# Causal masks of the row maxima: added by the Vector engine for units of one head, by the Tensor engine for units of several, with one pass's item table laid out anew

## The chip, the cores and the metric

One core of a Trainium2 chip runs the whole program. The metric is device time in microseconds (us) of one execution; the time of a kernel is the median of its runs.

## The reference, cut to what matters

The program is a four-layer model on an input of 32 batches of 512 tokens with 256 channels: attention (16 heads, one key and value head shared by all), a recurrent cell with a gated output, attention again (16 heads, each with its own keys and values), and the cell again. Each layer normalises its input and adds its output to it. The attention is the part that matters here:

```python
att = jnp.einsum('bthd,bsd->bhts', q, k) * scale
att = jnp.where(causal[None, None], att, -jnp.inf)   # a token sees itself and earlier ones
att = jax.nn.softmax(att, axis=-1)
y = jnp.einsum('bhts,bsd->bthd', att, v)
```

The kernel computes the softmax with the maximum of each row subtracted. So for every head and every query it needs the largest masked score, before it can take exponentials.

## The kernel before, in words

The engines are PE (TensorE, matmuls; PEld are its weight loads), DVE (VectorE), ACT (ScalarE), POOL (GpSimd), and SP, which issues the transfers.

There are two passes over the 32 batches: pass A does the first attention and the gates of the cell, pass B the second attention and the gates of the second cell. A last stage adds the cell's output row by row. Each pass is a software pipeline of steps. One step does the exponentials of batch b, the second half of the row maxima of batch b (and the first half of batch b+1), and projections, normalisations, gates and stores of batches b-1 to b+2. Steps 2 to 29 of each pass are one loop; the steps before and after it, in which some items are missing, are unrolled and fill and drain the pipeline.

The heads are taken in 4 groups of 4. A group has 11 score units in a fixed order, `MAX_UNITS`: four units of one head with 512 keys, four of one head with 384 keys, two units of two heads with 256 keys, and one unit of four heads with 128 keys. So a step has 44 units, 32 of them of one head, and 64 head blocks in all.

For the maxima of a unit, `scores_max` on PE multiplies queries and keys (line 985: `ks,qs` into a bank of `ps_max`, 512 columns at most) and then, for each head, adds the triangular mask into the last 128 columns by a second matmul, the identity times the mask (line 987: `neg_mask,ident_b`). `take_max` on DVE reduces the bank to one negated maximum per head and row (line 758, `neg_max`). There are two banks, so PE waits before a unit until DVE has taken the unit two before it (`max_taken`). When a group's 11 units are taken, PE transposes the maxima (items m0 to m3, line 1038), ACT and DVE split them into a high and a low bf16 part (`max_high`, `max_low`, lines 615 and 766), and SP writes the parts into two more rows of `qs` (items d0 to d3), so that the score matmul for the exponentials (`scores_exp`, line 998) subtracts the maximum by itself. ACT takes the exponentials (line 623), POOL zeroes the masked triangle (line 505), and PE multiplies with the values (line 1013). Line 921 is the helper by which every projection and gate is made, three float32 passes for each product.

The order of the work on each engine is written out by hand in `TABLES`, one table for each pass and engine: at unit u of the step, the engine first does the unit's own work (exponentials; on DVE the maximum) and then the items listed under u. On PE an `x` in the list is one `scores_max` unit. Semaphores, counted for each item, do the rest; an engine that comes to an item whose inputs are missing waits there with all that stands behind it.

At the end of each pass the last state of the cell is multiplied with a weight (items bias0 and bias1 on PE), DVE adds the row `bo_sb` (line 895) and keeps the sum in `c_bias`. In pass A the first half of `c_bias` also holds keys and values (`kv_sb`).

Of the kernel before, what the change touches and what calls it, by code (L numbers as in the profile page):

```python
# [11 lines left out]
P = 128  # L12
# [9 lines left out]
NEG = -1e30  # L22

# [55 lines left out]
for _items, _off in (("lx0 lx1 lx2 lxr lx3 lx4 xT0 xT1 load hload b0 b1 t0 t1 r0 r1 x2st", 2),  # L79
# [154 lines left out]
def build(nc, x, wts, cols, bo_rows, out):  # L234
    ctx = ExitStack()
    with ctx:
# [52 lines left out]
        neg_max = sb("neg_max", [P, GROUPS, 4, TB])  # L289
# [7 lines left out]
        neg_mask = sb("neg_mask", [P, P], BF16)  # L297
        col = sb("col", [P, 8])
        bo_sb = sb("bo_sb", [P, C])
# [13 lines left out]
        c_start, bias_stored, bias_loaded = sem("c_start"), sem("bias_stored"), sem("bias_loaded")  # L313
# [41 lines left out]
        def _(sp):  # L355
            sp.dma_start(col[:, :], cols).then_inc(small_loaded, 16)
            sp.dma_start(bo_sb[:, :], bo_rows).then_inc(small_loaded, 16)
# [75 lines left out]

            steps(sp, pass_a, step)

# [5 lines left out]
            steps(sp, pass_b, step)  # L441

# [37 lines left out]
        def _(pool):  # L480
# [12 lines left out]
            pool.affine_select(out=neg_mask[:, :], in_=neg_mask[:, :], compare_op=ALU.is_ge, fill=NEG,  # L493
# [70 lines left out]
        def _(act):  # L564
            act.wait_ge(small_loaded, 32)
# [41 lines left out]
            def max_high(ph, n, w, g):  # L607

                if g == 0:
                    wait(act, ph, "m_loaded3", n, 0)  # L610
                else:
                    wait(act, ph, f"m_loaded{g - 1}", n, 32)
                use = f"m{g}"
                wait_full(act, w, use)
                act.activation(m_part[0][:, :], ps_w[0:4 * TB, w.slot(use), 0:P], ACT.Copy).then_inc(S["m_high"], 1)
# [73 lines left out]
        def _(dve):  # L689
# [63 lines left out]
            def take_max(ph, n, u):  # L753
# [3 lines left out]
                wait(dve, ph, "max_full", n, u + 1)  # L757
                dve.tensor_reduce(neg_max[:, u // NU, heads[0]:heads[0] + k, qb],  # L758
                                  ps_max[:, u % MAX_BANKS, 0:k * width].rearrange("p (h n) -> p h n", h=k),
# [362 lines left out]
```

## Time and profile before

| | |
|---|---|
| median of 3 runs | 4735.67 us (4735.67 to 4736.73) |
| the profiled execution | 4735.87 us, its span 4734.2 us |
| PE busy | 4424.4 us, 93% of the span |
| DVE busy | 3397.1 us, 72% |
| ACT busy | 2489.5 us, 53% |
| POOL busy | 1749.3 us, 37% |
| granted clock of PE, mean | 0.969 of full speed |

Busy is the time in which at least one instruction of the engine ran; matmuls are pipelined and their records overlap, so for PE the distance from one start to the next tells more than the duration. The idle time before an instruction is put down to whatever released it.

### The profile page before, as it was taken

To read this page: it belongs to the slowest core of one execution; us is meant where nothing else is said; L and a number is where in the kernel's file an instruction comes from. 1 tells how busy PE (TensorE), PEld (TensorE's weight loads), DVE (VectorE), ACT (ScalarE), POOL (GpSimd) and SP (SyncE) were. 2 spreads that over 40 slices of the span, in tenths; PEclk is the share of its full clock that TensorE was granted. 3 is DMA by queue.
4 is the path that set the end of the run, shared out by engine and by line. 5 is a ranking of instruction groups with operands and counts; after the bars stand their busy time and mean duration, and the time that the engine had idled before them with its cause. 6 is when DMAs were issued, how large, how long until landed. Compare 5 with 4: busy or idle time off the path is not lost.

```text
span 4734.2 us, 112070 instructions
## 1 busy us (share of the span) xinstructions
PE 4424.4 (93%) x33168; PEld 2912.3 (62%) x33168; DVE 3397.1 (72%) x7121; ACT 2489.5 (53%) x4963; POOL 1749.3 (37%) x3343
## 2 busy tenths in 40 slices
PE   5999999999999999997899999999999999999930
PEld 2666666666666666665466666666666666666620
DVE  6777777777777777773777777777777777777522
ACT  2555555555555555552455555555555555555511
POOL 2333333333333333332343443443443443444224
PEclk9999999999999999998899999999999999999965
DMA  3222222222222222221443343343343343443248
GB/s 89 72 72 83 67 80 75 71 83 66 80 75 71 83 66 80 75 63 55 125 116 108 112 122 106 106 127 107 106 124 105 112 121 101 116 117 102 66 169 277
DMA packets 357506, 467.17 MB, mean 99 GB/s; under 512 B 54192, under 2 KB 306224, under 8 KB 357424
## 3 DMA queue, kind: packets, MB, share of 16 engines
q1 hardware_dynamic: 357424, 466.15, 34.5%
q8 instruction: 43, 0.70, 0.1%
q14 instruction: 39, 0.32, 0.0%
HBM read 285.61 MB, written 178.26 MB: 98 GB/s over the span
## 4 chain that ended last, share of the span: by engine, by line
PE 91%; issue 4%; DVE 2%; POOL 2%; ACT 0%; DMA 0%; SPq 0%; POOLq 0%; ACTq 0%; DVEq 0%
PE ps_w L921 39%; PE ps_y L1013 14%; PE ps_max L985 13%; PE ps_exp L998 12%; PE ps_w L937 6%; PE ps_max L987 5%; PE ps_w L1038 1%; DVE neg_max L758 1%; PE ps_w L970 0%; POOL x_in L557 0%; POOL xn L557 0%; POOL x_res L557 0%; DMA ks<-scratch 0%; SPq L387 0%; DVE xn L744 0%
## 5 line engine op out<-in xcount | busy, mean ns | idle before, releaser
L758 DVE TENSOR_REDUCE neg_max<-ps_max 128x1 f32<-128x512 f32 (+3 forms) x2816 | 1750.5, 637 | 747.3 <-PE ps_max L987 735.9
L505 POOL TENSOR_SCALAR_AFFINE_SELECT probs<-probs 128x128 f32<-128x128 f32 (+2 forms) x2816 | 1129.8, 408 | 2121.6 <-ACT probs L623 2087.9
L623 ACT ACTIVATE probs<-ps_exp 128x512 f32<-128x512 f32 (+1 forms) x2816 | 1464.8, 560 | 642.6 <-PE ps_exp L998 436.7
L985 PE MATMUL ps_max<-ks,qs 96*128 96x512 bf16 (+3 forms) x4096 | 1077.4, 306 | 33.5 <-DVE neg_max L758 19.6
L998 PE MATMUL ps_exp<-qs,ks 98*128 98x512 bf16 (+3 forms) x4096 | 930.0, 302 | 1.4 <-ACT probs L623 1.4
L987 PE MATMUL ps_max<-neg_mask,ident_b 128*128 128x128 bf16 x4096 | 799.3, 222 | 0.0
L1013 PE MATMUL ps_y<-probs,v_sb 128*32 128x512 f32 (+3 forms) x8192 | 752.3, 445 | 3.2 <-POOL probs L505 3.1
L985 PEld LDWEIGHTS ps_max<-ks,qs 96*128 96x128 bf16 x4096 | 399.0, 98 | 477.0 <-DVE neg_max L758 205.8
L635 ACT ACTIVATE gate<-ps_w,col 128x512 f32<-128x512 f32 x384 | 262.7, 690 | 567.8 <-PE ps_w L921 567.8
L998 PEld LDWEIGHTS ps_exp<-qs,ks 98*128 98x128 bf16 x4096 | 335.7, 98 | 306.4 <-ACT probs L623 132.7
L987 PEld LDWEIGHTS ps_max<-neg_mask,ident_b 128*128 128x128 bf16 x4096 | 407.6, 100 | 69.2 <-issue 1.2
L519 POOL TENSOR_TENSOR ln_t<-ln_t,power 128x4 f32<-128x4 f32 x128 | 130.1, 1017 | 651.7 <-DVE ln_t L737 649.0
L921 PE MATMUL ps_w<-tT_h,wh 128*128 128x512 f32 x768 | 349.9, 456 | 3.2 <-DVE tT_l L750 3.2
L921 PE MATMUL ps_w<-c_h,wh 128*128 128x512 f32 x768 | 329.1, 429 | 0.0
L1013 PEld LDWEIGHTS ps_y<-probs,v_sb 128*32 128x32 f32 x8192 | 167.9, 108 | 248.5 <-issue 158.7
L921 PE MATMUL ps_w<-wh,tT_h 128*128 128x256 f32 x1024 | 307.5, 300 | 3.8 <-DVE tT_l L750 3.5
L921 PE MATMUL ps_w<-tT_l,wh 128*128 128x512 f32 x768 | 304.8, 397 | 0.0
L921 PE MATMUL ps_w<-c_l,wh 128*128 128x512 f32 x768 | 303.9, 396 | 0.0
L921 PE MATMUL ps_w<-tT_h,wl 128*128 128x512 f32 x768 | 303.9, 396 | 0.0
L921 PE MATMUL ps_w<-c_h,wl 128*128 128x512 f32 x768 | 303.5, 395 | 0.0
L921 PE MATMUL ps_w<-wl,tT_h 128*128 128x256 f32 x1024 | 286.9, 280 | 0.0
L921 PE MATMUL ps_w<-wh,tT_l 128*128 128x256 f32 x1024 | 286.7, 280 | 0.0
(111 smaller groups left out, 6832.7 us busy)
## 6 DMA issues: line engine op xcount, KB each, us to landing
scratch<-parts SPq DMA_DIRECT2D x576, 128.0 KB
qs<-scratch SPq DMA_DIRECT2D x256, 192.0 KB, 3.0
qs<-scratch SPq DMA_DIRECT2D x256, 128.0 KB, 3.0
x_dram<-x_new SPq DMA_DIRECT2D x64, 512.0 KB, 4.6
ks<-scratch SPq DMA_DIRECT2D x128, 192.0 KB, 3.5
x_in<-x_dram SPq DMA_DIRECT2D x40, 512.0 KB, 4.4
x_res<-x_dram SPq DMA_DIRECT2D x40, 512.0 KB, 4.0
x_in<-x SPq DMA_DIRECT2D x32, 512.0 KB, 4.6
```

What stands on the lines that cost most here:

```text
L505: pool.affine_select(out=pr, in_=pr, compare_op=ALU.is_ge, fill=0.0, base=0, pattern=[[0, k], [1, P]], channel_multiplier=-1).then_inc(S[" ...
L519: pool.tensor_tensor(ln_t[i][:, 2, :], ln_t[i][:, 1, :], power[:, :], ALU.pow).then_inc(S[name], 1)
L623: act.activation(probs[:, P_AT[u], 0:used], ps_exp[:, E_AT[u], 0:used], ACT.Exp)\
L635: act.activation(gate[:, g, m, :], ps_w[:, w.slot(use), :], ACT.Tanh, bias=col[:, 2 * g + m:2 * g + m + 1], scale=0.5 if g < 2 else 1.0)\
L758: dve.tensor_reduce(neg_max[:, u // NU, heads[0]:heads[0] + k, qb], ps_max[:, u % MAX_BANKS, 0:k * width].rearrange("p (h n) -> p h n", h= ...
L921: ins = pe.matmul(dst, a, b, start=first and i == 0, stop=last and i == n - 1)
L937: ins = pe.transpose(bank[:, b * P:(b + 1) * P], src[:, b, k * P:(k + 1) * P], ident[:, :])
L985: pe.matmul(bank, qs[0:ROWS, 4 * g + j, qb * P:(qb + 1) * P], ks[0:ROWS, 4 * g if ph.shared else 4 * g + j, 0:width], start=True, stop=False)
L987: ins = pe.matmul(bank[:, width - P:width], ident_b[:, :], neg_mask[:, :], start=False, stop=True)
L998: ins = pe.matmul(ps_exp[:, E_AT[u], i * width:(i + 1) * width], ks[0:ROWS + 2, 4 * g if ph.shared else 4 * g + j, kb * P:(kb + 1) * P], q ...
L1013: ins = pe.matmul(ps_y[32 * j:32 * j + 32, T - width:T], v_sb[:, kb, g, v:v + 32], probs[:, P_AT[g * NU + unit], i * width:(i + 1) * width ...
L1038: filled(pe.transpose(claim(w, use)[0:4 * TB, 0:P], neg_max[:, g, :, :].rearrange("p h b -> p (h b)"), ident[:, :]), w, use)
```

## The change

- PE: in `scores_max`, a unit of one head is the one matmul of queries and keys, and no mask matmul follows. Units of two and four heads keep theirs. In a step 32 of the 64 mask matmuls go.
- DVE: in `take_max`, a unit of one head is a `tensor_tensor_reduce`: it adds the mask to the bank, writes the masked scores back into the bank in PSUM, and gives the maximum as a second output. Before it stand a register move, a wait on a constant that is long met, and the wait for the unit. Units of several heads keep `tensor_reduce`, now without the negation.
- The mask tile is 512 columns wide instead of 128: zeros, and the triangle in the last 128. The maxima are kept unnegated (`row_max`); the sign is turned when they are split, by ACT's scale and by a DVE instruction of another kind in place of the subtraction.
- To make room, `bo_sb` goes. SP loads the row into all of `c_bias` at the end of each pass, four transfers after the last item of the pass, and DVE adds the matmul's result to it, two instructions of 512 elements in place of four of 256.
- The table of pass B is laid out anew for all engines; that of pass A is unchanged.

```diff
 # take_max, DVE
-                wait(dve, ph, "max_full", n, u + 1)
-                dve.tensor_reduce(neg_max[:, u // NU, heads[0]:heads[0] + k, qb],
-                                  ps_max[:, u % MAX_BANKS, 0:k * width].rearrange("p (h n) -> p h n", h=k),
-                                  AX.X, ALU.max, negate=True).then_inc(S["max_taken"], 1)
+                if k > 1:
+                    wait(dve, ph, "max_full", n, u + 1)
+                    dve.tensor_reduce(row_max[:, u // NU, heads[0]:heads[0] + k, qb],
+                                      ps_max[:, u % MAX_BANKS, 0:k * width].rearrange("p (h n) -> p h n", h=k),
+                                      AX.X, ALU.max).then_inc(S["max_taken"], 1)
+                    return
+                full = dve.to_reg(ph.val("max_full", n, u + 1))
+                dve.wait_ge(consts, 3 + GROUPS)
+                dve.wait_ge(S["max_full"], full)
+                bank = ps_max[:, u % MAX_BANKS, 0:width]
+                dve.tensor_tensor_reduce(out=bank, in0=bank, in1=neg_mask[:, T - width:T], scale=1.0, scalar=LOWEST,
+                                         op0=ALU.add, op1=ALU.max,
+                                         accum_out=row_max[:, u // NU, heads[0], qb:qb + 1])\
+                    .then_inc(S["max_taken"], 1)
 # scores_max, PE
-                    pe.matmul(bank, qs[0:ROWS, 4 * g + j, qb * P:(qb + 1) * P],
-                              ks[0:ROWS, 4 * g if ph.shared else 4 * g + j, 0:width], start=True, stop=False)
-                    ins = pe.matmul(bank[:, width - P:width], ident_b[:, :], neg_mask[:, :], start=False, stop=True)
+                    ins = pe.matmul(bank, qs[0:ROWS, 4 * g + j, qb * P:(qb + 1) * P],
+                                    ks[0:ROWS, 4 * g if ph.shared else 4 * g + j, 0:width], start=True,
+                                    stop=len(heads) == 1)
+                    if len(heads) > 1:
+                        ins = pe.matmul(bank[:, width - P:width], ident_b[:, :], neg_mask[:, T - P:T], start=False,
+                                        stop=True)
 # max_high, ACT, and max_low, DVE
-                act.activation(m_part[0][:, :], ps_w[0:4 * TB, w.slot(use), 0:P], ACT.Copy).then_inc(S["m_high"], 1)
+                act.activation(m_part[0][:, :], ps_w[0:4 * TB, w.slot(use), 0:P], ACT.Copy, scale=-1.0)\
+                    .then_inc(S["m_high"], 1)
-                dve.tensor_tensor(m_part[1][:, :], ps_w[0:4 * TB, w.slot(use), 0:P],
-                                  m_part[0][:, :], ALU.subtract).then_inc(work_free[w.slot(use)], 1)
+                dve.scalar_tensor_tensor(out=m_part[1][:, :], in0=ps_w[0:4 * TB, w.slot(use), 0:P], scalar=-1.0,
+                                         in1=m_part[0][:, :], op0=ALU.mult, op1=ALU.subtract)\
+                    .then_inc(work_free[w.slot(use)], 1)
 # SP: the row bo, at the start of the program before, at the end of each pass after
-            sp.dma_start(bo_sb[:, :], bo_rows).then_inc(small_loaded, 16)
+            def load_bo():
+                for b in range(TB):
+                    sp.dma_start(c_bias[:, b, :], bo_rows).then_inc(bo_loaded, 16)
             steps(sp, pass_a, step)
+            wait_freed(sp, Bank("A", NB - 2), OFF["v1"], "v0", "v1")
+            load_bo()
...
             steps(sp, pass_b, step)
+            wait(sp, pass_b, "hb_sum", NB - 1, 2)
+            load_bo()
 # DVE, end of each pass
+                dve.wait_ge(bo_loaded, 16 * TB * (1 if ph.shared else 2))
                 for i, use in enumerate(BIAS):
                     wait_full(dve, w, use)
-                    for b in range(2):
-                        ins = dve.tensor_tensor(c_bias[:, 2 * i + b, :], ps_w[:, w.slot(use), b * C:(b + 1) * C],
-                                                bo_sb[:, :], ALU.add)
-                    ins.then_inc(work_free[w.slot(use)], 1)
+                    half = c_bias[:, 2 * i:2 * i + 2, :].rearrange("p b c -> p (b c)")
+                    dve.tensor_tensor(half, ps_w[:, w.slot(use), :], half, ALU.add).then_inc(work_free[w.slot(use)], 1)
 # TABLES["B"], PE's rows (those of the other engines are laid out anew too)
-        "PE": {1: "p3.2 p3.3 x m1 x", 2: "y3 x q0 x", 3: "yT0 x", 5: "x k0 x", 6: "x", 7: "yT1",
-               8: "x x p0.0 x o0 o1", 9: "v0 q1", 10: "x x v1 p0.1 m2", 12: "x p0.2 sT0 x sT1", 13: "x",
...
+        "PE": {0: "x", 1: "p3.2 m1 p3.3", 2: "x", 3: "x", 4: "y3 x q0 x yT0", 7: "x x", 8: "k0 x yT1",
+               9: "x p0.0 x o0 o1 q1", 10: "p0.1 x", 12: "v0 x v1 p0.2 x sT0 sT1 p0.3 x x",
...
```

## Rows read from the trace of the kernel before

**Rows 1.** The page, part 4: the chain that ended last, by line
```profile
PE ps_w L921 39%; PE ps_y L1013 14%; PE ps_max L985 13%; PE ps_exp L998 12%; PE ps_w L937 6%; PE ps_max L987 5%; PE ps_w L1038 1%; DVE neg_max L758 1%; PE ps_w L970 0%; POOL x_in L557 0%; POOL xn L557 0%; POOL x_res L557 0%; DMA ks<-scratch 0%; SPq L387 0%; DVE xn L744 0%
```
**Rows 2.** Busy time by stretch: length, busy of PE, PEld, DVE, ACT, POOL; clock
```profile
170.00:2070.00 1900.00, 1900.00 (x14541) 1235.32 (x14541) 1467.76 (x3178) 1082.80 (x2198) 678.18 (x1420) 1.00 0.27 75
2070.00:2300.00 230.00, 183.16 (x1161) 122.77 (x1159) 124.99 (x253) 86.22 (x165) 59.55 (x103) 0.86 0.27 78
2300.00:4270.00 1970.00, 1965.89 (x14861) 1315.84 (x14861) 1483.49 (x3081) 1093.36 (x2179) 808.20 (x1521) 1.00 0.40 112
```
**Rows 3.** Waits of PE, whole span: total us, times, longest
```profile
PE ps_max L985 <- DVE neg_max L758: 19.6, 27, 4.2
```
**Rows 4.** The mask matmuls of line 987 alone, by stretch: PE and PEld busy (count)
```profile
170.00:2070.00 1900.00, 358.01 (x1846) 182.19 (x1846) 1.00 0.27 75
2300.00:4270.00 1970.00, 345.30 (x1795) 177.44 (x1795) 1.00 0.40 112
```
**Rows 5.** PE in order of time, pass A: start us, duration us, instruction
```profile
1058.91 0.38 PE L985 MATMUL ps_max<-ks,qs 96*128 96x512 bf16 x1
1059.13 0.22 PE L987 MATMUL ps_max<-neg_mask,ident_b 128*128 128x128 bf16 x1
1059.19 0.38 PE L998 MATMUL ps_exp<-qs,ks 98*128 98x512 bf16 x1
...
1060.29 0.33 PE L985 MATMUL ps_max<-ks,qs 96*128 96x384 bf16 x1
```
**Rows 6.** PE in order of time, pass A: units ahead of line 921
```profile
1024.44 0.38 PE L985 MATMUL ps_max<-ks,qs 96*128 96x512 bf16 x1
...
1025.01 0.39 PE L921 MATMUL ps_w<-tT_l,wh 128*128 128x512 f32 x1
...
1028.13 0.38 PE L998 MATMUL ps_exp<-qs,ks 98*128 98x512 bf16 x1
...
1028.59 0.39 PE L921 MATMUL ps_w<-tT_l,wh 128*128 128x512 f32 x1
...
1031.82 0.33 PE L998 MATMUL ps_exp<-qs,ks 98*128 98x384 bf16 x1
...
1032.21 0.39 PE L921 MATMUL ps_w<-tT_l,wh 128*128 128x512 f32 x1
...
1035.29 0.34 PE L985 MATMUL ps_max<-ks,qs 96*128 96x384 bf16 x1
...
1035.81 0.40 PE L921 MATMUL ps_w<-tT_l,wh 128*128 128x512 f32 x1
```
**Rows 7.** PE in order of time: one-head masks directly ahead of line 921, first and last
```profile
1014.33 0.22 PE L987 MATMUL ps_max<-neg_mask,ident_b 128*128 128x128 bf16 x1
...
1060.45 0.22 PE L987 MATMUL ps_max<-neg_mask,ident_b 128*128 128x128 bf16 x1
...
3000.48 0.22 PE L987 MATMUL ps_max<-neg_mask,ident_b 128*128 128x128 bf16 x1
...
3061.66 0.22 PE L987 MATMUL ps_max<-neg_mask,ident_b 128*128 128x128 bf16 x1
```
**Rows 8.** DVE groups, 500 to 2200 us: shape, count, busy us, mean ns, idle before
```profile
L758 DVE TENSOR_REDUCE neg_max<-ps_max 128x1 f32<-128x512 f32 x399 | 261.8, 682 | 41.5 <-PE ps_max L987 41.5
...
L774 DVE SCALAR_TENSOR_TENSOR rest<-ps_w,parts 128x512 f32<-128x512 f32 x72 | 49.4, 686 | 59.0 <-ACT parts L585 55.8
...
L728 DVE TENSOR_TENSOR ln_t<-stats 128x4 f32<-128x4 f32 x49 | 7.8, 159 | 0.0
```
**Rows 9.** DVE in order of time, pass A: two units back to back
```profile
1058.78 1.29 DVE L758 TENSOR_REDUCE neg_max<-ps_max 128x1 f32<-128x512 f32 x2 [0.24 <-PE ps_max L987]
```
**Rows 10.** The end of pass A: SP's last store, DVE's second sum
```profile
2208.80 0.37 SPq L420 DMA_DIRECT2D ha_dram<-h_out  x1
...
2214.76 0.76 DVE L895 TENSOR_TENSOR c_bias<-ps_w,bo_sb 128x256 f32<-128x256 f32 x2 [1.48 <-PE ps_w L921]
```
**Rows 11.** Transfers, whole span: count, KB each, median us from issue to landing
```profile
qs<-scratch SPq DMA_DIRECT2D x256, 128.0 KB, 3.0
```

More of the change, by code:

```diff
@@ L22 @@
 NEG = -1e30
+LOWEST = -3e38
 Q_RUNS = ((0, 0, 3), (3, 0, 2), (5, 0, 1))
@@ L288, in build @@
         kv_sb = c_bias[:, 0:2, :].rearrange("p b c -> p (b c)")
-        neg_max = sb("neg_max", [P, GROUPS, 4, TB])
+        row_max = sb("row_max", [P, GROUPS, 4, TB])
         m_part = [sb(f"m_part{i}", [4 * TB, P], BF16) for i in range(2)]
@@ L296, in build @@
         ident_b = sb("ident_b", [P, P], BF16)
-        neg_mask = sb("neg_mask", [P, P], BF16)
+        neg_mask = sb("neg_mask", [P, TB * P], BF16)
         col = sb("col", [P, 8])
-        bo_sb = sb("bo_sb", [P, C])
         ps_exp = ctx.enter_context(nc.psum_tensor("ps_exp", [P, EXP_BANKS, 512], F32))
@@ L312, in build @@
         small_loaded, col_half = sem("small_loaded"), sem("col_half")
-        c_start, bias_stored, bias_loaded = sem("c_start"), sem("bias_stored"), sem("bias_loaded")
+        c_start, bo_loaded = sem("c_start"), sem("bo_loaded")
+        bias_stored, bias_loaded = sem("bias_stored"), sem("bias_loaded")
         c_loaded = [sem(f"c_loaded{i}") for i in range(XC)]
@@ L491, in _ @@
                                base=0, pattern=[[-1, P]], channel_multiplier=1).then_inc(consts, 1)
-            pool.affine_select(out=neg_mask[:, :], in_=neg_mask[:, :], compare_op=ALU.is_ge, fill=NEG,
+            pool.affine_select(out=neg_mask[:, T - P:T], in_=neg_mask[:, T - P:T], compare_op=ALU.is_ge, fill=NEG,
                                base=0, pattern=[[-1, P]], channel_multiplier=1).then_inc(consts, 1)
@@ L564, in _ @@
         def _(act):
-            act.wait_ge(small_loaded, 32)
+            act.wait_ge(small_loaded, 16)
             act.activation(col[:, 0:4], col[:, 0:4], ACT.Copy, scale=0.5).then_inc(col_half, 1)
@@ L1038, in item @@
                     filled(pe.transpose(claim(w, use)[0:4 * TB, 0:P],
-                                        neg_max[:, g, :, :].rearrange("p h b -> p (h b)"), ident[:, :]), w, use)
+                                        row_max[:, g, :, :].rearrange("p h b -> p (h b)"), ident[:, :]), w, use)
                 elif use == "lat":
```

28 rows, old and new, of the table TABLES are left out of this document.

## The prediction

> **What bounds the kernel now.** I read the chain that ended last, then the busy time by stretch, then PE's waits, then PE in order of time. In the chain the reader is to see that nearly every share belongs to PE, line 987 with 5% [rows 1]; 5% of 4734 us over the 4096 mask matmuls is 58 ns for each. In the stretches: from 170 to 2070 us and from 2300 to 4270 us PE is never idle, or for 4 us, at the full clock of 2.4 GHz, while DVE works 77% and 75% of the time [rows 2]. Over the whole span PE waited 27 times for DVE to take a maximum, 19.6 us in all [rows 3]; asked for 500 to 2000 us alone, the same view has no row, so these waits lie where a pass fills and drains. Hence two saturated stretches, 3870 us together, in which time is what PE's own instructions take from start to start. Between and around them PE waits for others, and its work counts for less.
>
> **What leaves PE.** Line 987 has 1846 instances in the first stretch and 1795 in the second [rows 4]; half of them follow units of one head, so 923 and 898 go, and 227 of the 2048 lie outside. The price of one depends on what follows.
> - Ahead of a bf16 matmul: the unit's matmul starts at 1058.91, the mask at 1059.13, the next at 1059.19 [rows 5]. The 512 columns take 0.22 us, the mask adds 0.06. Its weight load is covered by the matmul before.
> - Ahead of line 921: from the start of a 512-column unit with mask to the second matmul of line 921 it is 0.57 us; from a 512-column matmul of line 998, which has no mask and the same size, 0.46. With 384 columns it is 0.52 against 0.39 [rows 6]. So 0.11 and 0.13, taken as 0.12: the long float32 weight load does not fit behind 128 columns but does behind 512, and removing the mask gives that back too.
>
> In one step of pass A 7 of the 32 masks stand directly ahead of line 921, in one of pass B 8 [rows 7], which shows the first and the last of the 7 and of the 8. A step of A saves 7 x 0.12 + 25 x 0.06 = 2.34 us, 0.073 for each mask; one of B 8 x 0.12 + 24 x 0.06 = 2.40, 0.075. The stretches give 923 x 0.073 = 67.4 and 898 x 0.075 = 67.4 us. The other 227 are worth 17 us if all count and nothing if none does; PE's idle share between the stretches is 20% [rows 2], so I take half, 8.5. Sum 143 us.
>
> **What comes to DVE.** No row shows a `tensor_tensor_reduce`. A reduction of 512 takes 682 ns, and line 774, which reads a bank and a second operand like the new one, 686 for the same size [rows 8]: the streaming costs the same, and the lower bound is 0 more (a gain is excluded: as many elements pass). Back to back a unit advances DVE by 0.60 us (1.29 for two of 0.69) [rows 9], so some 85 ns of each duration overlap with the next. The second output, the maximum, comes after the last element; the nearest row is the smallest operation, 159 ns long [rows 8], or 75 ns of advance. Upper bound: all 159. I take 75, since I see no reason for a stop between the two outputs. The register move and the wait on a met constant run on the sequencer while the engine is busy with the instruction before; where DVE has idled they add at most what is in that upper bound.
>
> The Trainium skill, page "VectorE: DVE Perf Modes", section "Two Vector instructions with no wait between them", says that an operation that also writes out its accumulator is two instructions, the main one and a read of the accumulator. No run here shows it yet; by it the price is the smallest operation's and not zero, and by line 774 alone the stall term below would be 0 and the forecast 4593.
>
> What 75 ns does: 32 x 75 = 2.4 us a step, and DVE has 432 us of idle time over 28.9 steps in the first stretch (1846 / 64), 14.9 us a step [rows 2, 4]. The load fits. What counts is where units come close together. The tightest place I found in pass A: DVE's two units end at 1058.78 + 1.29 = 1060.07, and PE claims the bank of the second at 1060.29, 0.22 us later [rows 5, 9]. After the change PE comes two masks earlier, 0.12, and DVE is late by two prices, 0.15: short by 0.05 us. Behind DVE's late unit stand the split of the maxima and a bank that PE needs at once. For this and places like it I put 0.15 us a step in A, 4.3 us; for B, whose order is new, the same, 4.2. At 159 ns the same place is short by 0.22.
>
> The other edits of the DVE and ACT split exchange one instruction for one (256 of each) and cost nothing; their cover, if a few ns are added, is the same idle time.
>
> **Table of pass B.** I laid PE's new order beside the old. The instructions are the same but for the masks. What can differ is how often a float32 weight load stands behind a short bf16 matmul, at 0.05 to 0.07 us each: by my count of the two tables, mask-free, such neighbours differ by fewer than five. I take 0, with 0.3 us a step to both sides, 8 us. SP's `store`, `load`, `res` and `x2st` trade places, issues and all, past the writes of parts and maxima on the same queue; from 2450 to 4250 us the view of PE's waits is empty, so no transfer is late there now, and I price them at 0 and leave the rest to the second rival.
>
> **The ends of the passes.** SP's last store of pass A is issued at 2208.80; four more issues at about 0.45 us (the store's own is 0.37) end near 2211, and a 128 KB transfer lands about 3.0 us after its issue [rows 10, 11]: 2214. The second sum starts at 2214.76 [rows 10] and needs only its own 0.7 us, as before. Cost 0 to 2 us for both passes, taken as 1: DVE waits there with nothing else queued but the next pass's start. SP's own new waits are for banks and sums of earlier batches, long done; behind its four issues stand the next pass's loads, which wait for the last store to land anyway. The removed load at the start gains at most one issue, 0.4 us; left out. The wider zeroing of the mask is hidden by the weights' loading.
>
> **Sum.** 143 - 8.5 + (-1) = 134 us less than the profiled execution's 4735.9 (span 4734.2; the median of the runs, 4735.67, is the same within 0.2): 4602 us.
>
> **The rivals.**
> 1. DVE falls behind in the dense places. If a unit costs 159 ns or more over the reduction, the place above is short by 0.22 us and its neighbours too; at 0.4 to 0.9 us a step over 57 steps instead of 0.15, 14 to 43 us are given back: about 4630. For it: a second output that no row prices. Against: most idle times before DVE's units leave room, and 14.9 us a step is six times 2.4.
> 2. Pass B's new order stalls somewhere on each step and its gain goes: 4602 + 63 = 4665. For it: every item moved. Against: the order changes no amount of work.
> 3. Slower: the new operation streams at half speed, because it reads and writes the same bank or because the second output takes a port. A one-head unit then costs 0.53 us more at 512 and 0.40 at 384, 0.47 on average, 15 us a step. DVE's 50.8 us of work a step in A become 65.8, the length of a step now (1900 / 28.9), before any wait; with 2 to 3 us of waits that cannot be filled, A takes some 2.5 us a step more, B 1 (53.0 + 15 + 3.4 against 70.2): 29 x 2.5 + 28 = 100 us, 4835. It decides from about 0.4 us over the reduction. Against it: line 774 streams two operands at full speed, though not back into the bank. The Trainium skill, page "Vector Engine (DVE) Microarchitecture Reference", section "7. Points that are easy to get wrong", says that a scalar-tensor-tensor operation with two SBUF sources that are not bf16 halves its rate because no port is left for the accumulator; here one source is a bank and the other bf16, so by that rule this does not happen, and no run yet shows it.
>
> **How the numbers follow.** Forecast 0.62 (4585 to 4620); a fuller gain, with the ramps and B's order on the good side, 0.07 (143 + 8.5 + 8 = 160, 4576); rival 1 0.15; rival 2 0.07; rival 3 0.09. The range runs from 4572 to 4650, which leaves out rivals 2 and 3 and the tails. A measurement of this kernel tells about 0.2%, 10 us, from no change. Faster by more than that: all but rival 3 and a little of rival 2, 0.89; within it 0.02; slower 0.09.
>
> **What would show it.** Right: line 987 with 2048 instances; the two stretches still without idle PE, shorter by about 2.2 us a step; the unit's operation near 0.69 us, or up to 0.85 with its second output; few new waits of PE on line 758's successor. Wrong: a duration near 1.2 us, DVE at 95% and PE waiting for it on every step (rival 3); PE waits of some tenths of a us at the dense places (rival 1); pass A shorter and pass B not (rival 2).

## The result, and the profile after

The changed kernel takes 4617.55 us (median of 4 runs, 4612.44 to 4621.15) against 4735.81 before; the ratio is 0.9749, with a 95% interval of 0.9732 to 0.9766. The profiled execution took 4616.72 us, its span 4615.0. The forecast was 4602 within 4572 to 4650: the sign and the main mechanism (PE's masks) were right, what I said of DVE's price was right in size and not in kind, and of the 134 us that I had summed 118 came. The runs of the changed kernel spread by 0.2%; those of the kernel before spread by 0.02% here and by up to 0.2% beside the experiments.

The chain that ended last, by line; beside [rows 1] the mask matmul (line 1008 now) went from 5% to 3%:
```profile
PE ps_w L940 39%; PE ps_y L1035 15%; PE ps_max L1004 14%; PE ps_exp L1020 13%; PE ps_w L956 6%; PE ps_max L1008 3%; PE ps_w L1060 1%; POOL x_in L565 0%; POOL xn L565 0%; PE ps_w L989 0%; POOL x_res L565 0%; DVE wh L704 0%; DVE ps_max L776 0%; DVE wl L706 0%; ACT probs L632 0%
```
Busy time by stretch, columns as in [rows 2]; the stretches move up because pass A is shorter:
```profile
150.00:2000.00 1850.00, 1849.35 (x13631) 1184.15 (x13632) 1506.44 (x4109) 1078.48 (x2201) 664.48 (x1419) 1.00 0.28 77
2000.00:2230.00 230.00, 187.02 (x1145) 123.66 (x1144) 125.34 (x318) 88.15 (x172) 64.11 (x113) 0.85 0.27 75
2230.00:4140.00 1910.00, 1902.02 (x13927) 1249.27 (x13927) 1449.98 (x3970) 1100.92 (x2177) 769.37 (x1512) 1.00 0.42 116
```
PE is still saturated in both passes at the full clock, and DVE is at 81% and 76%. PE's waits for a maximum over the whole span went from 19.6 us [rows 3] to 25.2 in two rows, and asked for the middle of either pass alone the view still has no row; waits that are too short for it come up below:
```profile
PE ps_max L1004 <- DVE row_max L776: 23.1, 33, 4.1
PE ps_max L1004 <- DVE row_max L768: 2.1, 6, 0.5
```
The groups: the mask matmul has its 2048 instances (page), and on DVE (500 to 2200 us; mean ns of one behind the busy time) the new operation is two instructions:
```profile
L1008 PE MATMUL ps_max<-neg_mask,ident_b 128*128 128x128 bf16 x2048 | 345.7, 222 | 0.0
```
```profile
L776 DVE CUSTOM_DVE_ANT_0 ps_max<-ps_max,neg_mask 128x512 f32<-128x512 f32 x400 | 271.4, 704 | 36.2 <-PE ps_max L1004 32.7
L776 DVE CUSTOM_DVE_ANT_0 ps_max<-ps_max,neg_mask 128x384 f32<-128x384 f32 x399 | 221.8, 566 | 58.2 <-PE ps_max L1004 56.5
L776 DVE DVE_READ_ACCUMULATOR2_ANT row_max<- 128x1 f32 x798 | 111.9, 140 | 0.0
```
704 ns for 512 columns against 682 for the reduction [rows 8]: it streams about as fast as the reduction though it writes back into the bank it reads.

**Steps.** Since the passes repeat one step, I read the runs below by the length of a step: the mean distance, over 27 steps of each pass, between two executions of the branch that ends DVE's loop. Time is the median; the ratio is to the runs of the kernel before on the same chip.

| kernel | step of A, us | step of B, us | time, us | ratio, 95% interval |
|---|---|---|---|---|
| before | 65.80 | 70.35 | 4735.8 | |
| changed | 63.89 | 68.35 | 4617.6 | 0.9749, 0.9732 to 0.9766 |
| changed, run again | 63.91 | 68.36 | 4619.4 | 0.9753, 0.9740 to 0.9766 |
| e1: new table of B alone | 65.80 | 70.20 | 4727.9 | 0.9985, 0.9976 to 0.9994 |
| e2: changed, old table of B | 63.91 | 68.58 | 4624.0 | 0.9767, 0.9753 to 0.9780 |
| e3: no mask for one-head maxima | 63.71 | 68.20 | 4605.6 | 0.9726, 0.9710 to 0.9742 |
| e4: PE keeps all masks, DVE adds too | 65.89 | 70.57 | 4747.7 | 1.0027, 1.0018 to 1.0037 |
| e5a: 0.2 us more DVE work a unit | 64.55 | 68.65 | 4660.6 | 0.9844, 0.9827 to 0.9860 |
| e5b: 0.6 and 0.46 us more | 70.35 | 73.48 | 5000.8 | 1.0564, 1.0546 to 1.0581 |
| e6: an exp unit later in A | 63.87 | 68.36 | 4619.4 | 0.9756, 0.9743 to 0.9770 |
| e7: DVE adds in 512-column units only | 65.03 | 69.28 | 4682.8 | 0.9896, 0.9881 to 0.9911 |
| e8: DVE adds in all units | 63.44 | 71.62 | 4694.1 | 0.9919, 0.9905 to 0.9933 |
| e9: DVE adds in two-head units too | 63.10 | 70.31 | 4649.1 | 0.9818, 0.9805 to 0.9832 |
| e10: e9 with its code moved | 63.11 | 67.38 | 4572.4 | 0.9653, 0.9639 to 0.9666 |

### The profile page after: what moved, and what is told of

It reads as the page before. It is cut to its first block, busy times and chain, and to the rows that moved or that the text cites. A ratio compares the mean times of both kernels' runs of the same rounds, so it can differ in the third digit from the quotient of the medians.

```text
span 4615.0 us, 112499 instructions
## 1 busy us (share of the span) xinstructions
PE 4297.2 (93%) x31120; PEld 2782.0 (60%) x31120; DVE 3406.1 (74%) x9165; ACT 2494.3 (54%) x4963; POOL 1699.4 (37%) x3343
## 4 chain that ended last, share of the span: by engine, by line
PE 91%; issue 4%; POOL 2%; DVE 2%; DMA 1%; ACT 0%; SPq 0%; POOLq 0%; DVEq 0%; ACTq 0%
PE ps_w L940 39%; PE ps_y L1035 15%; PE ps_max L1004 14%; PE ps_exp L1020 13%; PE ps_w L956 6%; PE ps_max L1008 3%; PE ps_w L1060 1%; POOL x_in L565 0%; POOL xn L565 0%; PE ps_w L989 0%; POOL x_res L565 0%; DVE wh L704 0%; DVE ps_max L776 0%; DVE wl L706 0%; ACT probs L632 0%
## 5 line engine op out<-in xcount | busy, mean ns | idle before, releaser
L513 POOL TENSOR_SCALAR_AFFINE_SELECT probs<-probs 128x128 f32<-128x128 f32 (+2 forms) x2816 | 1072.2, 387 | 2088.8 <-ACT probs L632 2055.0
L776 DVE CUSTOM_DVE_ANT_0 ps_max<-ps_max,neg_mask 128x512 f32<-128x512 f32 (+1 forms) x2048 | 1269.1, 633 | 409.1 <-PE ps_max L1004 400.9
L1004 PE MATMUL ps_max<-ks,qs 96*128 96x512 bf16 (+3 forms) x4096 | 1057.3, 307 | 36.8 <-DVE row_max L776 23.1
L1035 PE MATMUL ps_y<-probs,v_sb 128*32 128x512 f32 (+3 forms) x8192 | 765.4, 446 | 4.6 <-POOL probs L513 4.5
L1004 PEld LDWEIGHTS ps_max<-ks,qs 96*128 96x128 bf16 x4096 | 379.8, 98 | 564.2 <-issue 259.5
L768 DVE TENSOR_REDUCE row_max<-ps_max 128x2 f32<-128x512 f32 (+1 forms) x768 | 511.0, 686 | 249.5 <-PE ps_max L1008 248.9
L521 POOL TENSOR_TENSOR parts<-rest,parts 128x512 bf16<-128x512 f32 x224 | 267.2, 1193 | 236.0 <-ACT parts L599 236.0
L1008 PE MATMUL ps_max<-neg_mask,ident_b 128*128 128x128 bf16 x2048 | 345.7, 222 | 0.0
L940 PE MATMUL ps_w<-c_h,wh 128*128 128x512 f32 x768 | 342.2, 446 | 0.0
L776 DVE DVE_READ_ACCUMULATOR2_ANT row_max<- 128x1 f32 x2048 | 287.9, 141 | 0.0
```

What stands on the lines that cost most here:

```text
L513: pool.affine_select(out=pr, in_=pr, compare_op=ALU.is_ge, fill=0.0, base=0, pattern=[[0, k], [1, P]], channel_multiplier=-1).then_inc(S[" ...
L521: pool.tensor_tensor(part[:, 2 if unit % 2 == 0 else 0, :], rest[:, at % 2, :], part[:, 1, :], ALU.subtract).then_inc(S["part3"], 1)
L768: dve.tensor_reduce(row_max[:, u // NU, heads[0]:heads[0] + k, qb], ps_max[:, u % MAX_BANKS, 0:k * width].rearrange("p (h n) -> p h n", h= ...
L776: dve.tensor_tensor_reduce(out=bank, in0=bank, in1=neg_mask[:, T - width:T], scale=1.0, scalar=LOWEST, op0=ALU.add, op1=ALU.max, accum_out ...
L940: ins = pe.matmul(dst, a, b, start=first and i == 0, stop=last and i == n - 1)
L1004: ins = pe.matmul(bank, qs[0:ROWS, 4 * g + j, qb * P:(qb + 1) * P], ks[0:ROWS, 4 * g if ph.shared else 4 * g + j, 0:width], start=True, st ...
```

## The experiments

### Is it the masks or the new order of pass B?

Three kernels beside each other: the changed one again; e1, the kernel before with nothing but the new table:
```diff
     "B": {
-        "PE": {1: "p3.2 p3.3 x m1 x", 2: "y3 x q0 x", 3: "yT0 x", ...
+        "PE": {0: "x", 1: "p3.2 m1 p3.3", 2: "x", 3: "x", 4: "y3 x q0 x yT0", ...
```
and e2, the changed kernel with that edit undone.

> The changed kernel once more, on the chip on which the three kernels beside it run, as the measure for them. Theory (PE's own masks are the gain, the order of pass B adds nothing): 4612 to 4621 us, the spread seen so far, a ratio of 0.975 to the kernel before.

> The kernel before with the new table of pass B alone; all masks stay with PE. Theory (the layout is worth nothing by itself): 4728 to 4744 us, that is 4736 within 8, and steps of pass B of 70.1 to 70.6 us. Rival (the new table brings part of the gain in pass B, whose steps became 2.0 us shorter): 4680 to 4710, steps of B near 69.3. Second rival (the table is laid for a PE without these masks and fits worse with them): 4750 or more.

> The changed kernel with the old table of pass B: masks of the one-head units on DVE, everything as before else. Theory (masks alone): 4615 to 4630 us, steps of pass B of 68.3 to 68.6. Rival (the new table was needed to fit the DVE's longer operation, so that the old one stalls at each dense place of B): 4640 to 4675, steps of B of 69 to 70.

The new table alone shortens a step of B by 0.15 us and the run by 6.6 us (0.15%); undone, it costs 0.23 us a step and 4.7 us (0.10%). So the order is worth 5 to 7 us with the masks or without. The time of e1 lies just below my lower bound for e1 and the gain within the 8 us that the forecast left for it. Nearly all of the rest is the masks': a step of A, whose table is untouched, fell by 1.91 us.

### What the new operation costs

e3 takes the maxima of one-head units by the plain reduction, without any mask; e4 keeps every mask on PE and lets DVE add as well (cut to the lines that matter):
```diff
 e3 (DVE)
-                if k > 1:
                     wait(dve, ph, "max_full", n, u + 1)
                     dve.tensor_reduce(row_max[...], ps_max[...], AX.X, ALU.max).then_inc(S["max_taken"], 1)
-                    return
-                dve.tensor_tensor_reduce(...)
 e4 (PE, old table of B)
-                                    stop=len(heads) == 1)
-                    if len(heads) > 1:
-                        ins = pe.matmul(bank[:, width - P:width], ident_b[:, :], neg_mask[:, T - P:T], ...
+                                    stop=False)
+                    ins = pe.matmul(bank[:, width - P:width], ident_b[:, :], neg_mask[:, T - P:T], ...
```

> The changed kernel without any mask for the maxima of the one-head units: DVE takes them by the plain reduction. The causal mask is left out of these maxima (the exponents are then shifted by an upper bound). It shows what PE's masks are worth when DVE pays nothing. Theory (the new operation costs DVE almost nothing, 10 to 20 ns of advance a unit, and the stalls at the tight place are mostly PE coming early): 4608 to 4616 us, steps of A 63.65 to 63.9. Rival (the changed kernel loses some 10 to 25 us to the new operation's second instruction): 4590 to 4605, steps of A 63.0 to 63.5.

> The kernel with the old table of pass B in which PE keeps all of its masks and DVE adds the mask as well (added twice, the maxima stay the same): the new operation's price by itself. Theory (hidden in DVE's idle time): 4733 to 4742 us, PE's steps as before, 65.8 and 70.35. Rival (DVE falls behind in the dense places already with this operation): 4750 to 4780.

From both sides the price is about the same: 12 us a run (4617.6 to 4605.6; 4747.7 to 4735.0). The intervals are wide for so small a thing: e4's alone leaves 9 to 18 us, and those of e3 and of the changed kernel overlap; the steps tell it better, since within a pass they agree to some hundredths of a us, and by them it is 9 us from either side. Both times lie between the ranges of the two theories; the steps of e3 are within the first's. So the operation isn't hidden, and it isn't dear: it costs PE 0.09 to 0.18 us a step in A and 0.15 to 0.22 in B. Where, the tight place shows that the forecast had named [rows 5, 9]: DVE's two units back to back, and PE back at the second bank. DVE and PE of the changed kernel, in order of time, pass A (of PE the units of line 1004 alone):
```profile
1029.17 0.39 PE L1004 MATMUL ps_max<-ks,qs 96*128 96x512 bf16 x1
1029.71 0.70 DVE L776 CUSTOM_DVE_ANT_0 ps_max<-ps_max,neg_mask 128x512 f32<-128x512 f32 x1
1029.73 0.38 PE L1004 MATMUL ps_max<-ks,qs 96*128 96x512 bf16 x1
1030.32 0.14 DVE L776 DVE_READ_ACCUMULATOR2_ANT row_max<- 128x1 f32 x1
1030.32 0.73 DVE L776 CUSTOM_DVE_ANT_0 ps_max<-ps_max,neg_mask 128x512 f32<-128x512 f32 x1
1030.77 0.74 PE L1004 MATMUL ps_max<-ks,qs 96*128 96x512 bf16 x2
1030.97 0.14 DVE L776 DVE_READ_ACCUMULATOR2_ANT row_max<- 128x1 f32 x1
1030.97 0.27 DVE L785 SCALAR_TENSOR_TENSOR m_part<-ps_w,m_part 16x128 bf16<-16x128 f32 x1
1031.17 0.10 PEld L1004 LDWEIGHTS ps_max<-ks,qs 96*128 96x128 bf16 x1 [0.46 <-DVE row_max L776]
```
and of e3, where PE goes on at once (its two units of line 994 take 0.54 together, not 0.74):
```profile
1027.55 2.09 DVE L767 TENSOR_REDUCE row_max<-ps_max 128x1 f32<-128x512 f32 x3
...
1029.52 0.54 PE L994 MATMUL ps_max<-ks,qs 96*128 96x512 bf16 x2
```
Three numbers come out of such rows, each the median over all units of its kind:

- **Distance.** The next DVE instruction starts with the accumulator's read (1030.97 twice), 0.615 us after the unit's start for 512 columns and 0.483 for 384, against 0.608 and 0.474 for the reduction. So most units hold DVE's queue 8 ns longer, not 75. Right behind another unit's read, where 344 of the 2048 stand, it is more: 0.648 and 0.515 (from 1030.32 to 1030.97), against 0.598 and 0.465 for a reduction behind a reduction, 50 ns.
- **Release.** PE goes on 58 ns behind the end of the read (1030.97 + 0.14 + 0.06 = 1031.17), 815 ns behind the unit's start; behind a reduction it went on 58 ns after its end too, but that is 749 after the start. So a bank is freed 66 ns later, and 110 later by a unit that stands right behind another's read.
- **Start.** Where DVE has idled, a reduction starts 37 ns after the end of PE's last matmul (675 units in the loops of the kernel before). The new operation starts 146 after (594 units; 1029.17 + 0.39 to 1029.71). It brings two waits, for the mask and for the bank; the trace shows the one for the bank as an instruction of its own on DVE's sequencer, and the operation carries the one for the mask. In e5a, below, a plain reduction stands behind that separate wait and starts 106 ns after PE: by these differences 69 ns go with the separate wait and the other 40 with the operation.

At the tight place these add up along DVE's two units (means of 27 steps of A, against e3): the first starts 110 ns later, the second 118 (110 + 8), and the bank of the second is free 228 ns later (118 + 110). In e3 PE came to that bank 43 ns after it was free. So 228 - 43 = 185 ns are left, and the stall is 184 ns a step (the interval between the two units of line 1004 is 0.40 there, 0.22 in e3). e4 checks it with another reserve: in the kernel before, PE comes 151 ns after the bank is free, which leaves 77, and e4 is 70 ns longer at this place. A version in which the mask is waited for once, so that the operation can carry the bank's wait itself, was not tried.

### Can the tight place be relieved?

```diff
     "A": {
-        "PE": {..., 4: "x x lat yT0 x x p0.0 yT1 x", 6: "q0",
+        "PE": {..., 4: "x", 5: "x lat yT0 x x p0.0 yT1 x", 6: "q0",
```

> The changed kernel with one exp unit of pass A's table moved from two places ahead of the `lat` item to one step position later, so that PE claims the two banks of the tight place later while DVE is still with its two units. Theory (PE loses about 0.25 us a step there): steps of A 0.15 to 0.3 us shorter than in the changed kernel (63.9), 4 to 9 us in all, near 4609. Rival (the wait only moves to the next claim of a bank): steps within 0.05 us of the changed kernel's, same time.

Steps of A stay (63.87 against 63.91), as the rival had it: the wait moves to the next claim of a bank, though not one of `ps_max`. The exp unit now fills the gap at the tight place:
```profile
1029.60 0.38 PE L1004 MATMUL ps_max<-ks,qs 96*128 96x512 bf16 x1
1029.82 0.33 PE L1020 MATMUL ps_exp<-qs,ks 98*128 98x384 bf16 x1
1030.00 0.34 PE L1004 MATMUL ps_max<-ks,qs 96*128 96x384 bf16 x1
```
and further on, where the matmuls that read `lat` (item q0) have lost that unit ahead of them, it takes 0.54 us instead of 0.39 from the start of the matmul ahead of them to the second of them (means of 27 steps). The trace shows what they wait for: a work bank (`ps_w`) that DVE's `tT_l` (line 759) has to read first. In both kernels `tT_l` ends 7.60 us after the step's branch, and PE's wait for the bank (line 947) is met at 7.64. In the changed kernel the matmul ahead starts at 7.68, and the wait costs nothing; in e6 it starts at 7.52, and PE stands. So here too it is DVE that sets the time.

### What a mask is worth

```diff
-                if k > 1:
+                if k > 1 or width < T:
...
-                                    stop=len(heads) == 1)
-                    if len(heads) > 1:
+                                    stop=len(heads) == 1 and width == T)
+                    if len(heads) > 1 or width < T:
```

> The changed kernel with the mask moved to DVE for the one-head units of 512 columns alone; the 16 units a step of 384 columns keep the mask as a matmul. Theory (the forecast's price of a mask, 0.06 us ahead of bf16 and 0.12 ahead of a float32 weight load, holds for both widths): of the 2.34 us a step in A half goes, steps of A near 64.7 to 64.8, of B near 69.2, and 4670 to 4680 us in all. Second theory (behind 384 columns a mask is worth some 10 ns less, since the next matmul starts later behind the shorter unit): a little more than half of the gain is with the 512s, steps of A 64.55 to 64.7, 4660 to 4672 us.

Neither: the 16 masks behind 512 columns bring 0.77 us of A's step, the 16 behind 384 bring 1.14, the reverse of my second theory. The intervals of the traces say why. From a one-head unit's start to the next matmul the removal saves 0.059 us at both widths, where that is a bf16 one, a transposition or line 1035. From its start to the second matmul of line 940 it saves 0.11 (0.52 to 0.41 at 384, 0.57 to 0.45 at 512). Of the seven units a step ahead of line 940, six have 384 columns and one has 512; and the stall of 0.18 falls on a unit of 512. So 1 x 0.11 + 15 x 0.059 - 0.18 = 0.82 and 6 x 0.11 + 10 x 0.059 - 0.07 = 1.18, both 0.04 to 0.05 above what was measured. The 0.07 is missing behind the first of the six, where line 940 waits for DVE's split of the maxima (line 785) to free its bank, in e3 too.

### From which price on does DVE decide?

```diff
+        spare = sb("spare", [P, GROUPS, 4, TB])
...
                 bank = ps_max[:, u % MAX_BANKS, 0:width]
+                dve.tensor_reduce(spare[:, u // NU, heads[0]:heads[0] + 1, qb],
+                                  neg_mask[:, 0:P].rearrange("p (h n) -> p h n", h=1), AX.X, ALU.max)
                 dve.tensor_tensor_reduce(out=bank, ...
```
(e5b: `0:width` instead of `0:P`.)

> The changed kernel with a further reduction of 128 columns of the mask on DVE ahead of each one-head unit's operation, after its wait; its result is not used. It puts about 0.2 us on each unit, a price beyond the upper bound of 0.16 that I gave for the new operation. Theory (the first rival of the forecast holds at such a price: the dense places are short by 0.2 us and more): 4630 to 4665 us, 14 to 45 more than the changed kernel. Rival (the order has room for it): 4615 to 4625.

> The changed kernel with a further reduction of the mask over the unit's full width (512 or 384 columns) on DVE ahead of each one-head unit's operation; its result is not used. It puts about 0.6 or 0.47 us on each unit, as the operation at half speed would have. Theory (the slower rival of the forecast has its price right): 4800 to 4870 us, DVE busy 95% in pass A and PE waiting for it in each step. If DVE's load alone decided, with no stalls before it is full: 4620 to 4700.

The additional instruction takes 0.198 us of DVE's queue in e5a: 6.3 us a step, and the run is 43 us longer than the changed kernel's. The first rival of the forecast priced 159 ns or more at 14 to 43 us, so it had the right size, at its upper end. In e5b it is 0.597 and 0.464, 17 us a step, and that costs 383 us, beyond what I had written for the slower rival and for e5b. Busy time and PE's waits of e5b, 500 to 2000 us:
```profile
500.00:2000.00 1500.00, 1407.07 (x10065) 868.05 (x10061) 1405.55 (x3714) 807.91 (x1626) 478.03 (x1048) 1.00 0.25 70
```
```profile
PE ps_max L1007 <- DVE row_max L779: 89.6, 213, 0.8
```
PE and DVE each work 94% and take turns waiting for each other. With DVE that full, its 6% of idle time can't be used, and a step of A is 6.5 us longer than the changed kernel's instead of the 4.4 that I would have had (65.8 + 2.5 against 63.9).

### The rest of the masks

e9 gives the new operation to the units of two heads too, one per head; e8 gives it to all:
```diff
-                if k > 1:
+                if k > 2:                              # e8: this branch goes
...
-                dve.tensor_tensor_reduce(out=bank, in0=bank, ..., accum_out=row_max[:, u // NU, heads[0], qb:qb + 1])
+                for i, j in enumerate(heads):
+                    bank = ps_max[:, u % MAX_BANKS, i * width:(i + 1) * width]
+                    ins = dve.tensor_tensor_reduce(out=bank, in0=bank, ..., accum_out=row_max[:, u // NU, j, qb:qb + 1])
+                ins.then_inc(S["max_taken"], 1)
...                                                    # PE leaves out the masks of these units
```

> The changed kernel, and the units of two heads by the new operation too, one per head (two of 256 columns where one reduction took 512); units of four heads keep the matmul. Theory (a mask on PE costs 0.06 us wherever it stands, and DVE pays only some 0.1 us more for two short operations than for one long): 16 masks a step go from PE, steps of A near 62.9 to 63.1, about 50 us less than the changed kernel, 4565 to 4580. Rival (the dense places take it back): 4600 to 4640.

> The changed kernel with no mask by matmul at all: every head's maximum by the new operation, two of 256 or four of 128 columns where one reduction took 512. From the starts seen (0.615 us apart for 512 columns, 0.483 for 384) a head of 256 takes DVE 0.35 us and one of 128 takes 0.22: 0.09 more for a unit of two heads and 0.27 for one of four, 1.8 us a step. Theory (that fits the idle time as the first part did): 32 masks a step go, steps of A near 62.0 to 62.3, 90 to 110 us less than the changed kernel, 4505 to 4530. Rival (DVE late at the units of four heads): 4540 to 4600.

Both times lie above all that was expected of them. In pass A e9 does what the theory said: 63.10 us a step, 0.79 less. In pass B its steps are 1.96 us longer than the changed kernel's, and PE waits 1.7 us in a place where the kernel before and the changed one have nothing. DVE and PE of e9 there, the last step's end and the next one's start (of PE the units of line 1005 alone):
```profile
2526.59 0.38 PE L1005 MATMUL ps_max<-ks,qs 96*128 96x512 bf16 x1
2526.80 0.69 DVE L759 TENSOR_TENSOR xT_l<-ps_w,xT_h 128x512 fp32r<-128x512 f32 x1
2529.95 0.70 DVE L777 CUSTOM_DVE_ANT_0 ps_max<-ps_max,neg_mask 128x512 f32<-128x512 f32 x1 [2.46 <-issue]
...
2530.76 0.39 PE L1005 MATMUL ps_max<-ks,qs 96*128 96x512 bf16 x1 [1.69 <-DVE row_max L777]
```
DVE stands still for 2.46 us, waiting for nothing that the profile shows ("issue"), though PE had filled the bank by 2526.97. `xT1` is the last item of DVE's table and the unit behind it the first of the next step: it is the place where the loop jumps back. DVE's sequencer has the branch at 2526.89 and its next instruction of any kind at 2529.72. The queues of the page, of the changed kernel and then of e9:
```profile
q14 instruction: 47, 0.38, 0.0%
```
```profile
q14 instruction: 184, 1.51, 0.1%
```
137 more packets, 1.13 MB: 5 packets of 8 KB in each step of pass B, one of them inside the gap (at 2527.9), and none in the steps of pass A. That the queue is DVE's I take from its growing when DVE's code alone grew. The loop that DVE runs in B has 302 instructions in e9, 270 in the changed kernel (counted in the trace with the register, wait and branch instructions). But e5a's has 302 as well, and loads nothing in its steps (49 packets), so it isn't the length alone. The Trainium skill, page "Runtime: NRT & Kernel Launch", section "Instruction fetch mechanics", says that an engine's instruction buffer holds two blocks, refilled in sequence, and that a taken branch to a target outside this window has to wait for the block to be loaded. By that rule it depends on where the blocks' borders cut the loop, which can be tried: e10 is e9 with 64 waits on DVE, met long before, ahead of pass B.
```diff
             for ph in (pass_a, pass_b):
+                for i in range(0 if ph.shared else 64):
+                    dve.wait_ge(consts, 3 + GROUPS)
                 steps(dve, ph, step)
```

> The kernel with the new operation in the units of two heads too, and 64 waits on a constant, met long before, on DVE between the passes: they do no work and only move the code of pass B's loop by 64 instructions. Theory (that kernel lost in pass B because DVE's loop, 302 instructions, lay so that its code was loaded anew in each step: 5 packets of 8 KB a step on an instruction queue, none in the other kernels, of which one has a loop of the same length): the packets go, steps of B fall from 70.9 to between 67.4 and 68.0, those of A stay at 63.1, 4565 to 4582 us in all, though there are more instructions. Rival (DVE's additional short operations make the dense places of B late): steps of B stay near 70, 4640 to 4652 us.

4572.4 us, 76.7 less than e9 with 64 instructions more. The page's queue and the same place of e10:
```profile
q14 instruction: 49, 0.40, 0.0%
```
```profile
2522.80 0.69 DVE L759 TENSOR_TENSOR xT_l<-ps_w,xT_h 128x512 fp32r<-128x512 f32 x1
2523.41 0.69 DVE L777 CUSTOM_DVE_ANT_0 ps_max<-ps_max,neg_mask 128x512 f32<-128x512 f32 x1
```
The packets and the gap are gone and nothing else was changed, so the loss of e9 was loading of code and not DVE's work; the trace agrees with the page's rule, though the packets are of 8 KB here where the page has blocks of 16 KiB.

The loss has a second part, which the waits don't show. A step of B takes 70.31 us in e9 and 67.38 in e10, 2.93 less, and PE waits only 1.7 of them. In 11 of 27 steps e9 takes 69.33 us on average; in the other 16, behind PE's wait, the granted clock falls from 1.00 to 0.50 (1.2 GHz) and rises again within the step, and they take 70.99 (the 70.9 in what was expected of e10 is the median of all). In the loops of e10 and of the changed kernel, where PE doesn't stand like that, it never falls. Pass B of e9, columns as in [rows 2]:
```profile
2500.00:4000.00 1500.00, 1462.01 (x10319) 950.60 (x10318) 1130.34 (x3537) 844.37 (x1666) 580.47 (x1152) 0.99 0.41 113
```
So of the 2.93 us some 1.95 are the standing still and 0.98 (16 of 27 times 1.66) the lower clock behind it.

e10 is the fastest kernel of this study: 3.5% below the kernel before, and 1% below the changed one.

In e8 the same loading happens (187 packets) and the clock falls in every step of B, so its pass B tells nothing of the units of four heads. Its pass A does: 63.44, 0.34 more than e9's. Four operations of 128 columns lie 0.25 us apart, not the 0.22 that I had taken, 1.0 us for a unit where one reduction takes 0.61, and PE waits behind them:
```profile
PE ps_w L951 <- DVE tok L753: 9.8, 24, 0.4
PE ps_max L999 <- DVE row_max L771: 3.9, 23, 0.2
```

## Why the prediction came out, point by point

- **PE's time is the sum of its instructions from start to start.** Right. Both passes are still saturated, and the gain is per step and the same in all steps (1.91 and 2.00 us, of which 0.15 in B are the table's; forecast 2.19 and 2.25 after the stalls).
- **The price of a mask.** Right ahead of bf16 (0.059 against 0.06), a little high ahead of the float32 load (0.11 against 0.12): for a step of A 7 x 0.11 + 25 x 0.059 = 2.25 instead of 2.34. For B the count was wrong: I took 8 masks ahead of line 921 from the old table, and in the new one 6 stand there: 6 x 0.11 + 26 x 0.059 = 2.19 instead of 2.40. With DVE's cost away, e3, the steps fell by 2.09 and by 2.00 (against e1). Of A's difference to 2.25, 0.08 is the wait for the split that a PE that comes earlier runs into, and the rest is spread over many places. Of B's 0.19, 0.09 lies at one place: PE comes to an exp unit of two heads before ACT (line 632) has read the bank, which ends 5.92 us after the step's branch in e3, and loads its weights at 5.97. The rest I did not trace to a place. Over 28.9 and 28.05 steps that is 60 and 56 us, where I had 67.4 twice. Of the terms that were mis-sized this is the largest, 18 us.
- **The ramps.** Taken at half, 8.5 us; e3 against e1 is 122.3 us, of which the steps carry 116.5, so 6.
- **DVE's price, and the stalls.** The bound of 0 to 159 ns held, but the 75 that I chose was of the wrong kind. I let it shift DVE's queue with each unit; the queue shifts by 8 ns, or by 50 right behind another unit's read. What grew is the way of a bank from PE to DVE and back, by 109 ns ahead of the unit and by 66 to 110 behind it. I had set the former aside as lying within the upper bound. The place was the one named. There I had 0.22 us in hand, less 0.12 for PE's coming earlier and 0.15 for two prices: short by 0.05. The runs show 209 ns, less 108, less 58 that PE takes to go on behind DVE's end and that I had left out, less 228 for two units: short by 185, and the stall is 184. That the 0.15 a step that I put down came near is luck: I meant it for this place and others like it, and in A the operation costs at this place alone (0.18; in B 0.15). By the Trainium skill, page "VectorE: DVE Perf Modes", section "Two Vector instructions with no wait between them", the operation is two instructions; the trace agrees, with 798 reads of 140 ns for 799 operations in the window, but the read costs the queue little since the next instruction starts with it.
- **Half speed (the slower rival).** Did not happen: 704 ns. That agrees with what the forecast cited from the Trainium skill, page "Vector Engine (DVE) Microarchitecture Reference", section "7. Points that are easy to get wrong": the halving is for two SBUF sources that are not bf16. Its price was too low all the same: at 17 us a step e5b loses 265 us against the kernel before, where I had 100 for 15.
- **The table of B.** Taken as 0 within 8 us; it is worth 6.6.
- **The ends of the passes.** Taken as 1 us; they cost nothing. DVE does wait for the row, 4.1 us in A and 4.0 in B, but its two sums then stand together and end 6.7 us after the issue of the last store, as before.
- **The first rival** had its price right (e5a) and its condition missing: the price did not reach 159 ns in the queue, and the one place where DVE's two units together were late by more cost 0.18 us a step, not 0.4.

The sum as the runs give it: 6.6 for the table, 122.3 for the masks, 12 off for the operation, 117 us; measured 118. These are differences of one chain of kernels (before, e1, e3, changed), so that they add up is no check. Against the forecast's 134 the masks brought 18 us less, the ramps 2 less, and DVE's price was 4 more, while the table brought 7 more and the ends 1: the misses partly cancel, and that the sum came within 16 us is in part luck.

## What to carry to other kernels

When an operation is replaced by one that also returns a reduction, price three things apart: how far it moves its queue, when it lets go of its buffer, and how soon it starts after its wait. Two engines that hand a buffer back and forth feel the last two even where the queue has slack. When work that should fit makes a loop slower by some 2 us an iteration at its start, look at the instruction queues of the page before moving work about: code that was loaded anew in each iteration was mended here by moving it by 64 instructions. And when a wait is longer than it looks in the sum, look at the granted clock behind it.

## What was not expected of the hardware

- A wait too many on an instruction becomes an instruction of its own: the start after PE's end went from 37 ns to 106 with a reduction behind it, and to 146 with the new operation.
- DVE's loop of 302 instructions loads nothing, or 5 packets of 8 KB in each step and then stands still for 2.46 us, according to where it lies; 64 met waits ahead of it gave back 76.7 us. A third of what it cost a step was PE's lower clock behind its wait.
- An addition that reads and writes the same bank with a second bf16 operand took 704 ns for 512 columns, 22 more than the plain reduction.
